# The last feed-forward stage of a four-layer kernel: whole-number weights in two single-pass products, its norm moved ahead, its last block in halves

**Profile.** One profiled execution on the slowest core, in us unless ns is written; L12 is line 12 of the kernel. 1 busy time (PEld: TensorE's weight loads), 2 busy tenths in 40 slices (PEclk: granted clock), 3 DMA queues, 4 the chain that ended last, 5 costly groups with the idle time before them and its releaser, 6 DMA issues.

```text
span 1148.3 us, 26816 instructions
## 1 busy us (share of the span) xinstructions
PE 1055.7 (92%) x9545; PEld 791.0 (69%) x9568; DVE 700.8 (61%) x1726; ACT 432.0 (38%) x919; POOL 439.8 (38%) x705
## 2 busy tenths in 40 slices
PE   3699999988799999999889999999999999997996
PEld 2355555545588888888667777777777777775775
DVE  2778888871573444444356666656676666657743
ACT  1166666665531332232533323322232322320374
POOL 4266777744543345431422222222222122201364
PEclk7799999997798999999999999999999999998999
DMA  4455555532302211212200000000000000000001
GB/s 105 96 123 120 114 121 121 119 89 86 97 1 63 54 50 51 56 52 40 97 10 11 10 11 11 10 12 10 11 8 10 6 11 11 11 1 1 1 29 46
DMA packets 60019, 54.20 MB, mean 47 GB/s; under 512 B 8495, under 2 KB 51887, under 8 KB 59895
## 3 DMA queue, kind: packets, MB, share of 16 engines
q1 hardware_dynamic: 45034, 36.85, 13.7%
q0 software_dynamic: 4320, 8.86, 3.1%
q10 hardware_dynamic: 10544, 6.84, 2.0%
HBM read 36.96 MB, written 15.56 MB: 46 GB/s over the span
## 4 chain that ended last, share of the span: by engine, by line
PE 68%; DVE 2%; POOL 1%; issue 1%; ACT 1%; DMA 1%; SPq 0%; ACTq 0%; DVEq 0%; POOLq 0%
PE bank L1032 9%; PE bank L1054 9%; PE bank L1077 8%; PE bank L968 6%; PE bank L1104 5%; PE bank L945 5%; PE bank L1039 5%; PE bank L1082 4%; PE bank L955 3%; PE bank L1151 2%; PE bank L1161 2%; PE bank L910 2%; PE bank L895 2%; PE bank L1096 1%; PE bank L943 1%
## 5 line engine op out<-in xcount | busy, mean ns | idle before, releaser
L1538 DVE TENSOR_TENSOR ET<-bank,dtab 128x512 f32<-128x512 f32 x192 | 128.3, 684 | 93.3 <-PE bank L1054 92.9
L1233 DVE TENSOR_REDUCE nm<-bank 128x2 f32<-128x512 f32 (+1 forms) x192 | 122.7, 683 | 45.6 <-PE bank L693 44.2
L1749 ACT ACTIVATE ET<-bank 128x512 f32<-128x512 f32 x192 | 108.4, 595 | 82.6 <-PE bank L714 75.2
L1032 PE MATMUL bank<-xt,wqkv 128*128 128x256 f32 x768 | 120.8, 298 | 11.5 <-POOL xt L2155 5.2
L1032 PEld LDWEIGHTS bank<-xt,wqkv 128*128 128x128 f32 x768 | 99.2, 192 | 36.0 <-issue 18.4
L1885 ACT ACTIVATE arenaB<-bank 128x512 f32<-128x512 f32 x62 | 37.1, 599 | 223.7 <-PE bank L1082 164.2
L1989 POOL TENSOR_SCALAR_AFFINE_SELECT ET<-ET 128x256 f32<-128x256 f32 (+1 forms) x192 | 90.8, 486 | 71.1 <-ACT ET L1749 69.3
L1054 PE MATMUL bank<-arenaA 64*128 64x128 f32 (+1 forms) x1024 | 112.2, 349 | 5.7 <-DVE ET L1538 5.7
L2092 POOL DMA_INDIRECT spare<-x,idx x71 | 67.6, 952 | 114.2 <-PE bank L933 93.7
L1077 PE MATMUL bank<-ET,arenaC 128*64 128x256 f32 (+1 forms) x1024 | 99.3, 337 | 0.0
L1896 ACT ACTIVATE arenaA<-bank,bq 128x256 f32<-128x256 f32 x128 | 60.9, 476 | 96.2 <-PE bank L1032 96.2
(11 more groups left out here) (222 smaller groups left out, 2101.3 us busy)
## 6 DMA issues: line engine op xcount, KB each, us to landing
scr<-arenaC SPq DMA_DIRECT2D x16, 384.0 KB, 3.0
arenaA<-scr SPq DMA_DIRECT2D x32, 192.0 KB
y<-spare SPq DMA_DIRECT2D x71, 64.0 KB
arenaA<-scr SPq DMA_DIRECT2D x32, 128.0 KB
w<-in_w ACTq DMA_DIRECT2D x16, 256.0 KB, 3.6
arenaC<-in_xT SPq DMA_DIRECT2D x16, 128.0 KB, 3.0
arenaA<-scr SPq DMA_DIRECT2D x32, 64.0 KB
X<-in_x ACTq DMA_DIRECT2D x16, 128.0 KB, 3.9
```

Source lines behind the costliest of these rows:

```text
L1032: last = nc.tensor.matmul(ps[:, k * S:(k + 1) * S], wqkv[v][:, k, j * P:(j + 1) * P], x[:, u, :], start=(n == 0), stop=(n == 2))
L1233: nc.vector.tensor_reduce(out, bank[max_bank(b, i // 2) + i % 2][:, :].rearrange("p (h k) -> p h k", k=keys), axis=AX.X, op=ALU.max, negat ...
L1538: nc.vector.tensor_tensor(ET3[:, j, :].rearrange("p (h q) -> p h q", h=shape[1]), bank[2 + j % 2][:, :].rearrange("p (h q) -> p h q", h=sh ...
L1749: nc.scalar.activation(ET[:, 3 * g + u, :], bank[i % 2][:, :], ACT.Exp, scale=DK0 ** -0.5).then_inc(exp_done, 1)
```

**Starting point.**

| what | before |
|---|---|
| time, median of 3 runs | 1154.04 us (1147.91 to 1154.49) |
| the profiled execution's own time | 1150.11 us |
| its span | 1148.3 us |
| TensorE busy with matmuls | 1055.7 us (92%) |
| VectorE busy | 700.8 us (61%) |
| ScalarE busy | 432.0 us (38%) |
| GpSimd busy | 439.8 us (38%) |
| TensorE's share of the chain that ended last | 68% |

**Task.**

```python
def _dequant(q, scales, g):
    K, N = q.shape
    w = (q.astype(jnp.float32) - 128.0).reshape(K // g, g, N) * scales[:, None, :]
    return w.reshape(K, N)
residual = x
mu = jnp.mean(x, axis=-1, keepdims=True)
var = jnp.mean(jnp.square(x - mu), axis=-1, keepdims=True)
h = (x - mu) * jax.lax.rsqrt(var + EPS) * ln_gamma + ln_beta
hf = h.reshape(-1, H)                 # H = 128
w1 = _dequant(fc1_q, fc1_scales, G)   # 128 x 512, G = 128: one scale per column
y = jax.nn.silu(hf @ w1 + fc1_bias)
w2 = _dequant(fc2_q, fc2_scales, G)   # 512 x 128
z = y @ w2 + fc2_bias
return residual + 0.5 * z.reshape(residual.shape)
```

**Patch.**

- The first weights are kept as whole numbers (q - 128) in fp32r; their scales go into the SiLU's `scale`, and the norm's beta is multiplied by the weights once, ahead (`turn_beta`, `fold_beta`), and goes into its bias.
- The transposed tokens times gamma are split into a coarse fp32r part (`hT[0]`, ScalarE) and the rest (`hT[1]`, VectorE, `fine_tokens`). `up4` multiplies both, 8 products of 128x512 in place of 4 in fp32.
- The norm ahead of the layer is taken by batches of two tiles within the steps of the cosine attention (batch b - 2 in step b), and the result for all tokens is kept in `normed`. GpSimd takes its root behind the gathers of the step.
- The final norm writes into `normed` too, so that a store no longer holds the single buffer `xn`.
- The last block is finished by halves: bank 6 for the second one, its own residual, root, norm and store.
- `transpose4(1)` and `transpose4(2)` stand earlier in TensorE's list, and ScalarE copies tokens ahead of `apply_last`.

```diff
-        f1 = sb("f1", [P, HID])
+        f1 = sb("f1", [P, HID], F32R)
...
-        hT = piece4(2 * BLK).rearrange("p (r t) -> p r t", r=2)
+        hT = [wqkv[u][:, 0, :].rearrange("p (r t) -> p r t", r=2) for u in range(2)]
+        normed = XT[:, :].rearrange("p (n d) -> p n d", d=D)
...
+            def turn_beta():
+                pe.wait_ge(sacc_done, NBLK)
+                pe.wait_ge(w3_in, 14 * 16)
+                pe.wait_ge(deq_step, 4)
+                for c in range(HC):
+                    last = nc.tensor.matmul(bank[7][:, c:c + 1], f1[:, c * P:(c + 1) * P].bitcast(F32), bet[:, :],
+                                            start=True, stop=True)
+                last.then_inc(beta_step, 1)
...
             def up4(n):
...
-                    nc.tensor.matmul(bank[c][:, :], f1[:, c * P:(c + 1) * P], hT[:, n % 2, :],
-                                     start=True, stop=True).then_inc(up4_ready, 1)
+                    nc.tensor.matmul(bank[c][:, :], f1[:, c * P:(c + 1) * P], hT[0][:, n % 2, :], start=True, stop=False)
+                pe.wait_ge(hT_fine, n + 1)
+                for c in range(HC):
+                    nc.tensor.matmul(bank[c][:, :], f1[:, c * P:(c + 1) * P], hT[1][:, n % 2, :],
+                                     start=False, stop=True).then_inc(up4_ready, 1)
...
+                        out = bank[6] if (n, half) == (NBLK - 1, 1) else bank[4 + n % 2]
...
             transpose4(0)
             weigh3(last_b, 2)
+            transpose4(1)
             up4(0)
             weigh3(last_b, 3)
-            transpose4(1)
             up4(1)
...
+            pe.wait_ge(att3_done, last_b.count(HG, HG))
+            transpose4(2)
             out_project3(last_b)
-            transpose4(2)
...
+            def moments(b):
+                dve.wait_ge(xn3_done, b.count(1, 1))
+                pass_on()
+                at = b.count(TPB)
+                for i in range(TPB):
+                    x = ...
+                    nc.vector.bn_stats(bst4[:, i, :], x).then_inc(pre_step, 1)
+                dve.wait_ge(pre_step, b.count(4, 2))
+                pass_on()
+                for i in range(TPB):
+                    nc.vector.bn_aggr(mv4[:, i, :], bst4[:, i, :]).then_inc(pre_step, 1)
+
+            def apply_pre(b):
+                dve.wait_ge(prstd_step, b.count(2, 2))
+                dve.wait_ge(xt3_done, b.count(2, 2))
...
+                    last = nc.vector.tensor_scalar(h, x, mv4[:, i, 0:1], rstd4[:, i:i + 1], ALU.subtract, ALU.mult)
+                last.then_inc(h_done, 1)
...
+            def cosformer(b):            # VectorE
...
+                    if j == 1 and prev2.valid():
+                        moments(prev2)
+                    if j == 10 and prev2.valid():
+                        apply_pre(prev2)
...
+            def fine_tokens(n):
+                dve.wait_ge(hT_copied, n + 1)
+                nc.vector.scalar_tensor_tensor(hT[1][:, n % 2, :], bank[7][:, :], gam[:, 0:1],
+                                               hT[0][:, n % 2, :].bitcast(F32), op0=ALU.mult, op1=ALU.subtract
+                                               ).then_inc(hT_fine, 1)
...
             for n in range(5, NBLK):
-                residual4(n)
+                fine_tokens(n)
+                residual4(n - 2)
+            residual4(NBLK - 2)
...
+            dve.wait_ge(xo_done, NBLK - 2)
+            for half in range(2):
+                residual_half(NBLK - 1, half)
...
-                                         bias=fb1[:, c:c + 1]).then_inc(silu_done, 1)
+                                         bias=beta1[:, 1, c:c + 1], scale=fs1[:, c:c + 1]).then_inc(silu_done, 1)
...
             def apply_last(n):
                 act.wait_ge(rstd4_step, 4 * n + 4)
-
-                wait(act, out_done, n * 16)
+                act.wait_ge(hT_ready, n + 1)
                 for i in range(TBK):
-                    last = nc.scalar.activation(xn[:, i, :], yo[:, n % 2, i, :], ACT.Identity,
+                    last = nc.scalar.activation(normed[:, n * TBK + i, :], yo[:, n % 2, i, :], ACT.Identity,
                                                 bias=offsetz[:, i:i + 1], scale=rstdz[:, i:i + 1])
...
                 if n < NBLK:
                     activations(n)
-                apply_last(n - 2)
                 if n + 1 < NBLK:
                     copy_tokens4(n + 1)
+                if n - 2 < NBLK - 1:
+                    apply_last(n - 2)
+            for half in range(2):
+                apply_half(NBLK - 1, half)
...
             def cosformer(b):            # GpSimd
                 nxt2, prev = b.plus(2), b.plus(-1)
                 if nxt2.valid():
                     fetch_experts(nxt2)
+                if b.plus(-2).valid():
+                    deviation_pre(b.plus(-2))
+                if nxt2.valid():
                     finish_sum(nxt2)
```

More of the change, by code:

```diff
@@ L264, in build @@
         ones3 = sb("ones3", [P, HG, 32])
-        f1 = sb("f1", [P, HID])
+        f1 = sb("f1", [P, HID], F32R)
         f2 = sb("f2", [P, HC, D])
         fb1 = sb("fb1", [P, HC])
+        fs1 = sb("fs1", [P, HC])
+        beta1 = sb("beta1", [P, 2, HC])
+        none = sb("none", [P, 1])
         fb2 = sb("fb2", [P, D])
@@ L375, in build @@
         yT = carve(arenaA3)(2 * HC * BLK).rearrange("p (r c t) -> p r c t", r=2, c=HC)
-        piece4 = carve(XT)
-        hT = piece4(2 * BLK).rearrange("p (r t) -> p r t", r=2)
-        xn2, base4, yo = (piece4(2 * BLK).rearrange("p (r t d) -> p r t d", r=2, d=D) for _ in range(3))
+        hT = [wqkv[u][:, 0, :].rearrange("p (r t) -> p r t", r=2) for u in range(2)]
+        normed = XT[:, :].rearrange("p (n d) -> p n d", d=D)
         pieceW = carve(wqkvf)
+        base4, yo = (pieceW(2 * BLK).rearrange("p (r t d) -> p r t d", r=2, d=D) for _ in range(2))
         half_bias = pieceW(D)
@@ L507, in build @@
         hT_copied = sem("hT_copied")
+        hT_fine = sem("hT_fine")
+        beta_step = sem("beta_step")
         up4_ready = sem("up4_ready")
@@ L576, in _ @@
             over_heads(sp, step)
-            for dst, name in ((bq, "bq"), (bk, "bk"), (dtab, "dtab"), (fb1, "fb1"), (gam, "gam"), (bet, "bet")):
+            for dst, name in ((bq, "bq"), (bk, "bk"), (dtab, "dtab"), (fb1, "fb1"), (fs1, "fs1"), (gam, "gam"), (bet, "bet")):
                 sp.dma_start(dst[:, :], t[name]).then_inc(w3_in, 16)
@@ L628, in store @@
                     out = out[:, n * TBK:(n + 1) * TBK, :] if isinstance(n, int) else out[:, bass.ds(n * TBK, TBK), :]
-                    sp.dma_start(out, xn[:, :, :]).then_inc(out_done, 16)
-            over_blocks(sp, store)
-            sp.wait_ge(out_done, NBLK * 16)
+                    done = normed[:, n * TBK:(n + 1) * TBK, :] if isinstance(n, int) else normed[:, bass.ds(n * TBK, TBK), :]
+                    sp.dma_start(out, done).then_inc(out_done, 16)
+            for n in range(NBLK - 1):
+                store(n)
+            for half in range(2):
+                at = (NBLK - 1) * TBK + 2 * half
+                sp.wait_ge(xo_done, NBLK + half)
+                sp.dma_start(t["out"].rearrange("(n p) d -> p n d", p=P)[:, at:at + 2, :], normed[:, at:at + 2, :]
+                             ).then_inc(out_done, 16)
+            sp.wait_ge(out_done, (NBLK + 1) * 16)
         @block.tensor
@@ L1129, in _ @@
             cosformer(Batch(-1, 2))
+            turn_beta()
             pe.wait_ge(w_coarse, 3)
@@ L1138, in transpose4 @@
             def transpose4(n):
-                pe.wait_ge(h_done, n + 1)
-                wait(pe, hT_copied, n)
+                pe.wait_ge(h_done, 2 * n + 2)
+                wait(pe, hT_fine, n)
                 for i in range(TBK):
-                    last = nc.tensor.transpose(bank[7][:, i * P:(i + 1) * P], xn2[:, n % 2, i, :], identf[:, :])
+                    last = nc.tensor.transpose(bank[7][:, i * P:(i + 1) * P], normed[:, n * TBK + i, :], identf[:, :])
                 last.then_inc(hT_ready, 1)
@@ L1160, in down4 @@
                     for c in range(HC):
-                        last = nc.tensor.matmul(bank[4 + n % 2][:, i * D:(i + 1) * D],
-                                                yT[:, n % 2, c, i * P:(i + 1) * P], f2[:, c, :],
+                        out = bank[6] if (n, half) == (NBLK - 1, 1) else bank[4 + n % 2]
+                        last = nc.tensor.matmul(out[:, i * D:(i + 1) * D], yT[:, n % 2, c, i * P:(i + 1) * P], f2[:, c, :],
                                                 start=(c == 0), stop=(c == HC - 1))
-                if half == 1:
+                if half == 1 or n == NBLK - 1:
                     last.then_inc(down4_ready, 1)
@@ L1596, in apply3 @@
                 last.then_inc(xn3_done, 1)
-            def cosformer(b, beside={}):
+            def moments(b):
[3 more added lines that the diff above has]
+                for i in range(TPB):
+                    x = X[:, at + i, :] if b.fixed() else X[:, bass.ds(at + i, 1), :].rearrange("p o d -> p (o d)")
```

(120 more changed lines are left out.)

25 lines of the change are left out of this document (7 added, 18 removed).

**Outcome.** The edit saved 1.3% of the run time.

The kernel takes 1136.76 us after the change (median of 4 runs, 1134.92 to 1137.96), against 1151.35 us before (4 runs by now, 1147.91 to 1154.49). The ratio is 0.9869, with a 95% interval of 0.983 to 0.9908: 14.6 us less, and faster by 1.3% at the median; the weak end of the interval is 0.9%. The profiled execution took 1134.92 us, its span is 1133.1 us.

What follows compares the result with a forecast made beforehand. TensorE was taken to set the time. Gains of 8 to 12, 2 to 3 and 1 to 2 us, against about 1 us for beta, were summed to 15 us, giving 1139 us, range 1131 to 1150 us.

Steps and rivals of the forecast that it cites:

- The product, 8 to 12 us: Last layer's first product: eight fp32r products take about 2.0 us against 3.44, saving 1.0 to 1.5 us a block, 8 to 12 in eight.
- Nothing else takes over: Last layer's eight blocks: TensorE keeps the pace at some 6 us a block, ScalarE needs 5.5 us, fine tokens come in time.
- The norm out of the last batch's step, 1 to 2 us: Last batch's step: moments and norm of two blocks leave VectorE's list, where TensorE waits for it, saving 1 to 2 us.
- The norm within the steady steps costs nothing: Steady cosine attention steps: the moved norm costs VectorE some 1.7 us in each of 16 and fits into its idle third.
- the strongest way to the other side: Steady steps: early moments and root delay weights TensorE awaits, 1.5 us in each of 16 steps, giving about 1164 us.
- The product with beta, 1 us: The added product with beta and its fold were counted against the gain, at about 1 us.
- Behind the last product, 2 to 3 us gained: Kernel's end: block 6's store no longer holds the buffer (2.29 us), half a block's residual, root and norm is shorter; 2 to 3 us.

**Why the prediction was right, and where it was not.**

The forecast was 1139 us, 15 us less than the 1154.04 us of the first three runs before, and faster by over 1%. Measured are 1136.76 us, 14.6 us less than the 1151.35 us of four runs before. The main cause is the first product of the last layer: as two single-pass products of whole-number weights it takes 1.84 us a block where one fp32 product takes 3.44, TensorE sets the pace of these blocks, and with that product alone put back to fp32 the kernel took 1145.55 us.

That the number came so near is in part luck. The forecast's terms are 8 to 12, 2 to 3 and 1 to 2 us less and 1 us more; their midpoints give 13 us and their ends 10 to 16, where the sum was put at 15. The spans of the two traces differ by 15.2 us: 11.1 of the product, some 5 of the norm, some 1.2 of waits for ScalarE's copies that the forecast did not have, less 1.0 lost behind the last product and 1.1 lost ahead of the last batch's step. One term had the wrong sign, and others made up for it.

**The product, 8 to 12 us: right, at 11.1 us.** It was priced from groups of three fp32r products of 512 columns, 0.89 us or 0.30 us each, with the guess that eight in a row take less each. Eight take 1.84 us, 0.23 us each. With the fp32 product put back, the last six blocks took 47.81 us against 38.27 and the first two 1.6 us more, 11.1 us in all. The Trainium skill, page TensorE: Matmul & The Clock Gate, section Step-by-step: what each phase is for, says that one column enters the array per cycle, so 512 columns take 213 ns at 2.4 GHz; the trace, with 230 ns at a granted clock of 1.00, is near it. The Trainium skill, page FP8 and Floating Point Precision, section TensorE Precision Notes, says that true fp32 takes four passes; four times 213 ns, an estimate from the two pages, is 0.85 us, and the trace, with 3.44 us for four products or 0.86 us each, agrees.

**Nothing else takes over: right for six blocks, not for the first two.** All eight were said to lie where TensorE sets the pace. In the last six it was busy 38.25 of 38.27 us, ScalarE 29.90 and VectorE 20.17; the fine tokens held TensorE back nowhere there. ScalarE was forecast at 5.5 us of 6 in a block, and one block had 5.10 of 5.85 us, the nearest limit. The first two blocks lie beside the rest of the attention. There their products got 3.2 us shorter, but the stretch only 1.6: TensorE now waited 1.0 us for VectorE's reciprocals and 0.2 us for ScalarE, and with the product put back to fp32 for neither. What did rise in the six blocks is the share of weight loads, from 36.59 of 49.41 us to 36.02 of 38.27: the same loads in less time. The Trainium skill, page Perfetto Trace Analysis, section Identifying the Most-Contended Engine, takes the busy share of weight loads, beside the share of peak arithmetic and in place of the matmuls' busy share, as a sign of how near TensorE is to its limit; here the matmuls' share hardly moved (98% to 100%) while that of the loads went from 74% to 94%, which agrees.

**The norm out of the last batch's step, 1 to 2 us: right in kind, too small in the trace.** That step went from 29.64 to 25.45 us, 4.2 us, and back to 29.56 with the norm alone put back, which made the six blocks 0.7 us longer too. Moments of 0.79 + 0.29 us and a norm of 1.11 us had stood in VectorE's list ahead of weights that TensorE waited for; that is what was counted, and these waits got 2.25 us shorter. Nearly all the rest is TensorE's clock, which the forecast left out: the granted clock of the step was 0.88 with the norm in it and 0.93 without, and the eight score products behind the first wait took 2.03 us against 1.14. How much of that is the norm's is open, as the kernel with the fp32 product had 0.87 with its norm moved. In the time of the whole kernel, putting the norm back cost 1.5 us by the medians, which is not told apart from nothing.

**Waits for ScalarE's copies: not in the forecast, some 1.2 us gained.** Before the change the transposes of the third block stood behind the attention's last output projection, and TensorE waited 0.87 us there for the copy of the tokens and took 3.70 us for the product behind it, not 3.44. After it they stand ahead of the projection, and that wait is gone. With the product put back to fp32 the two stretches of the eight blocks were still 2.0 us shorter than before, and putting the norm back gave up 0.8 of it; that the earlier transposes made the rest is read from the rows, and no run put them back alone.

**The norm within the steady steps costs nothing: right.** This was also the strongest way to the other side, 1.5 us in each of 16 steps (with 1139 us that makes 1163 us, where the forecast had 1164). In 60 us of the steady steps TensorE is busy 60.00 of 60.00 us before and after, and the steps are 30.58 us long in both, from one output projection to the next; VectorE went from 39.82 to 42.44 us in that window, 1.3 us a step, where 1.7 was the estimate. Steps at a turn of the loop are longer, and the second of two was 34.0 us after the change and 32.4 us before. TensorE's clock was at half in a part of it. But the kernel before, without the norm in these steps, had that at its first turn, 34.3 us long. The rows, first before and then after, give the span, the busy time of TensorE, its weight loads, VectorE, ScalarE and GpSimd, the granted clock (0.66 and 0.50), the share of DMA and GB/s:

```profile
759.00:763.00 4.00, 3.94 (x20) 3.03 (x20) 1.05 (x3) 0.84 (x2) 3.20 (x6) 0.66 0.10 25
```

```profile
886.00:889.40 3.40, 3.40 (x16) 2.14 (x16) 2.00 (x7) 0.30 (x1) 2.59 (x3) 0.50 0.14 36
```

And the kernel with the last block's scale on VectorE, whose norm lies in these steps too, had it at neither turn (32.4 and 32.9 us). So a long turn does not need the norm, and the norm does not always bring one; whether it makes one likelier is open.

**The product with beta, 1 us: it took that and cost nothing.** It falls into a wait for tokens that GpSimd prepares, at the start of the cosine attention. Before the change TensorE waited 3.13 us there; after it, it waited 0.70 us, took 1.07 us for this product, and waited 1.38 us more.

**Behind the last product, 2 to 3 us gained: wrong, 1.0 us were lost.** The forecast had the store of block 6 no longer hold the one output buffer, and half a block of residual, root and norm less. This step failed: it read the end of the kernel from the chain of waits, which leads through that store (2.29 us) to the last norm, and counted the wait and half a block's work as time of the kernel. The runs showed another end: GpSimd's closing instruction takes 5.8 us, and it starts when GpSimd has no more to do. Before the change it ended at 1148.0 us, 0.8 us behind the last store, so the store that held the buffer cost nothing: with the store free and the last block whole, it is 9.60 us from the last product to the end, against 9.70 before. The halves then made GpSimd later. Its part for the first half waited 1.82 us for ScalarE's norm of block 6, since both blocks share the buffers of the scale, and the second half came behind it, so GpSimd began to close 4.7 us behind the last product, and not 3.6. With the scale of the last block made on VectorE, and its root left out, the end came 6.2 us behind the last product in place of 10.7.

**What to carry to other kernels.**

Where TensorE is full, a product of small whole numbers can be split into two single-pass products, here 1.84 us in place of 3.44, and rows of the same form price it before it is built: groups of three gave at most 2.4 us. A shorter product pays in full only where no other engine comes next; beside the attention half of its gain was lost, most of it in a wait for VectorE. Work that stands in an engine's list ahead of what a waiting engine needs can move to a stretch where that engine has slack: there the step of 30.58 us kept its length, and the waits that it left got 2.25 us shorter. The end of a kernel is read from the closing instruction of each engine, not from the last store alone: in this kernel GpSimd's last work should end early, which was worth 4.5 us when it had none in the last block.

**What the runs showed of the hardware.**

- GpSimd's closing instruction took 5787 to 5804 ns in all six traces and ended last in each; TensorE's took 2200 ns, those of the other engines 13 to 1672 ns. No run showed what it does.
- In the last batch's step TensorE went on at full clock after 1.02 us without work (granted 1.00, eight score products in 1.14 us). After 2.25 and 2.38 us without work the same products took 1.87 to 2.08 us, at a granted clock of 0.50 to 0.57 in those stretches; 0.50 is the lower of its two levels, 1.2 of 2.4 GHz.
- The length of the idle time alone did not decide it. At the turns of the loop TensorE had 1.55 to 2.13 us without work: after 1.63 us the kernel after the change went on at half clock for a part of the next microseconds, and after 1.64 us the kernel before and after 2.05 us the kernel with the last scale on VectorE kept 1.00.
